# Causal attention, 16 heads of 8: four PSUM banks for the maximum pass, and scores head by head in a ring of three

## What was changed

The maximum pass gets a ring of four banks. The score buffer becomes a ring of three banks, each with one head of one unit. TensorE fills one bank (score and masks of one head) and signals it, then the other head's; ScalarE takes two exponentials of up to 512 columns where it took one of up to 1024, each released on its own. The counts that are waited for are doubled accordingly. In the model that lays out the order, a unit's scores are offered once the first of the two exponentials of the unit before is done, where they were offered once the whole exponential two units before was done.

```diff
--- before.py
+++ after.py
@@ -55,7 +55,8 @@
 HALF = 64
 NEG = -3.0e38
 
-P1_BANKS = 3
+P1_BANKS = 4
+S2_BANKS = 3
 SEGMENT = 64
 BACK_LOADS = 4
 KEEP_WARM = [18, 10]
@@ -101,8 +102,8 @@
             if before < len(scored): offers.append((max(pe, room+HOP, scored[before]+LANDING if n >= 3 else 0), 1, "piece"))
         if turn in split: offers.append((max(pe, room+HOP, split[turn]+HOP, rows.get(turn-2, 0)), 0, "turn"))
         e, p = len(scored), len(summed)
-        if e < len(UNITS) and len(exps) > e-2:
-            ready = exps[e-2] if e >= 2 else 0
+        if e < len(UNITS) and len(exps) > e-2 and (len(exps) > e-1 or e < 1):
+            ready = exps[e-1]-110-0.833*unit_cols(e-1)[1] if e else 0
             k = CHUNK_NO[UNITS[e][:2]]
             if UNITS[e][2] or k in rows: offers.append((max(pe, ready+HOP, rows.get(k, 0)), 2, "scores"))
         if 2*p+1 < len(exps):
@@ -150,7 +151,7 @@
                 continue
             if e == len(scored): break
             if e >= N_PROBS and len(summed) <= (e-N_PROBS)//2: break
-            scalar = max(scalar, scored[e]+HOP, summed[(e-N_PROBS)//2]+HOP if e >= N_PROBS else 0)+110+1.667*unit_cols(e)[1]
+            scalar = max(scalar, scored[e]+HOP, summed[(e-N_PROBS)//2]+HOP if e >= N_PROBS else 0)+2*(110+0.833*unit_cols(e)[1])
             exps.append(scalar)
             scalar_order.append(("exp", e))
             if LAST_UNIT[UNITS[e][:2]] == e: due.append(CHUNK_NO[UNITS[e][:2]])
@@ -248,7 +249,7 @@
         total = sb("total", [P, 2, SEGMENT]); inverse = sb("inverse", [P, 2, SEGMENT])
         normed = sb("normed", [P, 2, QB]); bias = sb("bias", [P, 1])
         p1 = ps("p1", [P, P1_BANKS, QB])
-        s2 = ps("s2", [P, 2, 2, QB])
+        s2 = ps("s2", [P, S2_BANKS, QB])
         acc = ps("acc", [P, QB])
         s_zero = sem("buffers_zeroed"); s_item = sem("p1_filled"); s_free = sem("p1_read")
         s_nm = sem("negmax_ready"); s_split = sem("negmax_split")
@@ -267,7 +268,7 @@
         @block.sync
         def _(sp):
             def load(n, part):
-                if n >= 3 and part == 0: sp.wait_ge(s_scores, LAST_UNIT[CHUNKS[4*(n-3)+3]]+1)
+                if n >= 3 and part == 0: sp.wait_ge(s_scores, 2*LAST_UNIT[CHUNKS[4*(n-3)+3]]+2)
                 head_rows.load(sp, n, part)
             def max_rows(k):
                 n, b = CHUNKS[k]
@@ -370,9 +371,10 @@
             for kind, x in SCALAR_ORDER:
                 if kind == "exp":
                     _, w = unit_cols(x)
-                    act.wait_ge(s_scores, x+1)
                     if x >= N_PROBS: act.wait_ge(s_pv, (x-N_PROBS)//2+1)
-                    act.activation(probs[:, x%N_PROBS, :, 0:w], s2[:, x%2, :, 0:w], ACT.Exp).then_inc(s_exp, 1)
+                    for h in range(2):
+                        act.wait_ge(s_scores, 2*x+h+1)
+                        act.activation(probs[:, x%N_PROBS, h, 0:w], s2[:, (2*x+h)%S2_BANKS, 0:w], ACT.Exp).then_inc(s_exp, 1)
                 else:
                     act.wait_ge(s_pv, LAST_UNIT[CHUNKS[x]]//2+1)
                     if x >= 2: act.wait_ge(s_out[x%2], 16*copies(x-2, x%2))
@@ -408,19 +410,19 @@
                 f, w = unit_cols(e)
                 k, u = CHUNK_NO[n, b], n%3
                 if t == 0: pe.wait_ge(s_rows[k%2], 32*(k//2+1))
-                if e >= 2: pe.wait_ge(s_exp, e-1)
                 for h in range(2):
-                    mm = pe.matmul(s2[:, e%2, h, 0:w], kb[head(h), u, t*P:(t+1)*P], qb[head(h), u, b*QB+f:(b+1)*QB], start=True, stop=True)
-                if t >= 4*b:
-                    for part in range(2):
-                        for h in range(2):
-                            mm = pe.matmul(s2[:, e%2, h, 0:P], c.ident_halves[head(h), part, :], c.mask_k[head(h), part, :], start=False, stop=True, skip_group_check=True)
-                mm.then_inc(s_scores, 1)
+                    unit = 2*e+h
+                    if unit >= S2_BANKS: pe.wait_ge(s_exp, unit+1-S2_BANKS)
+                    mm = pe.matmul(s2[:, unit%S2_BANKS, 0:w], kb[head(h), u, t*P:(t+1)*P], qb[head(h), u, b*QB+f:(b+1)*QB], start=True, stop=True)
+                    if t >= 4*b:
+                        for part in range(2):
+                            mm = pe.matmul(s2[:, unit%S2_BANKS, 0:P], c.ident_halves[head(h), part, :], c.mask_k[head(h), part, :], start=False, stop=True, skip_group_check=True)
+                    mm.then_inc(s_scores, 1)
             def pv(p):
                 n, b, t0 = UNITS[2*p]
                 k = CHUNK_NO[n, b]
                 if t0 == 0 and k: pe.wait_ge(s_copy, k)
-                pe.wait_ge(s_exp, 2*p+2)
+                pe.wait_ge(s_exp, 4*p+4)
                 if t0 == 0 and b == 0:
                     for strip in (1, 3):
                         pe.matmul(acc[32*strip:32*strip+HD+1, :], zeros[:, 0:HD+1], zeros[:, :], start=True, stop=True)
@@ -440,7 +442,7 @@
                     mm = pe.matmul(p1[:, j%2, SEGMENT*k:SEGMENT*(k+1)], pick_segment[:, k, :], inverse[:, j%2, :], start=True, stop=True)
                 mm.then_inc(s_wide, 1)
             def warm(many):
-                for _ in range(many): pe.matmul(s2[:, 0, 0, :], zeros[:, 0:P], zeros[:, :], start=True, stop=True)
+                for _ in range(many): pe.matmul(s2[:, 0, :], zeros[:, 0:P], zeros[:, :], start=True, stop=True)
             def project(j):
                 pe.wait_ge(s_norm, j+1)
                 if j: pe.wait_ge(s_ctx, j)
```

## The computation

```python
# B=1, S=2048, D=128, H=16, HD=8
q, k, v = split(xn @ qkv_w + qkv_b)                    # per head: 2048 x 8
scores = einsum('bhqd,bhkd->bhqk', q, k) / sqrt(HD)
scores = where(k_pos > q_pos, -inf, scores)            # second layer: plus slope * (k_pos - q_pos)
attn_w = softmax(scores, axis=-1)
attn = einsum('bhqk,bhkd->bhqd', attn_w, v)
out = attn @ out_w + out_b
...   # then norms, feed-forward parts and experts, which the change leaves alone
```

## The kernel as it stood

| what | us |
|---|---|
| median of three runs | 2161.04 |
| the profiled execution's own time | 2162.24 |
| its span in the trace | 2160.4 |
| PE busy over the span | 1861.9 (86%) |
| DVE busy | 1379.2 (64%) |
| ACT busy | 1038.9 (48%) |
| exponentials of the attention, L375, 640 instructions, busy | 538.6 |
| maxima of the attention, L335 and L334, 1280 pieces, busy | 484.3 and 232.2 |
| granted TensorE clock, 200 to 300 us | 0.95 |
| PE, DVE, ACT busy in the 100 us from 200 to 300 us | 94.69, 90.76, 71.09 |

### Profiler output for the unedited kernel

The page is one execution under the profiler, slowest core; times in us unless marked ns, Lnnn a source line. Parts: engine busy times, 40 slices in busy tenths (PEclk is TensorE's granted clock), DMA queues, the critical chain, the costliest instruction groups (busy, mean ns, idle before and its releaser), DMA issues. The chain is left out here.

```text
span 2160.4 us, 31234 instructions
## 1 busy us (share of the span) xinstructions
PE 1861.9 (86%) x10758; PEld 907.8 (42%) x10758; DVE 1379.2 (64%) x3566; ACT 1038.9 (48%) x1717; POOL 103.2 (5%) x198
## 2 busy tenths in 40 slices
PE   5499999997964877999999697589999997699998
PEld 3122232233333335777773333122232334466665
DVE  3589898973942575565657434589898973434443
ACT  4257676774444342434340324257676773333332
POOL 0100000000000000000000001000000000111110
PEclk9689999998986898999999698589999997799999
DMA  3211111001001030000000001211111001111110
GB/s 111 76 50 54 41 38 38 26 32 48 0 0 46 0 122 16 1 1 1 1 1 1 1 1 35 62 44 57 41 40 40 26 32 48 70 53 49 64 38 20
DMA packets 54953, 77.06 MB, mean 36 GB/s; under 512 B 12408, under 2 KB 36528, under 8 KB 53392
## 3 DMA queue, kind: packets, MB, share of 16 engines
q1 hardware_dynamic: 53944, 73.63, 10.8%
q10 hardware_dynamic: 864, 1.57, 0.2%
HBM read 46.54 MB, written 28.38 MB: 35 GB/s over the span
## 5 line engine op out<-in xcount | busy, mean ns | idle before, releaser
L375 ACT ACTIVATE att_probs<-att_s 128x1024 f32<-128x1024 f32 (+3 forms) x640 | 538.6, 900 | 298.8 <-PE att_s L413 190.5
L335 DVE TENSOR_REDUCE att_pmax<-att_p 128x1 f32<-128x512 f32 x768 | 484.3, 683 | 60.1 <-PE att_p L400 55.3
L400 PE MATMUL att_p<-kb,qb 64*128 64x512 bf16 (+3 forms) x1280 | 357.2, 378 | 47.0 <-DVE att_pmax L335 25.6
L432 PE MATMUL att_acc<-att_probs,vb 128*9 128x512 f32 (+3 forms) x2560 | 319.1, 553 | 0.0
L413 PE MATMUL att_s<-qb,kb 64*128 64x512 bf16 (+3 forms) x1280 | 272.8, 371 | 32.7 <-DMA qb<-att_turned 27.7
L400 PEld LDWEIGHTS att_p<-kb,qb 64*128 64x128 bf16 x1280 | 97.3, 95 | 410.1 <-DVE att_pmax L335 231.4
L334 DVE CUSTOM_DVE_ANT_0 att_masked<-att_p,consts 128x128 bf16<-128x128 f32 (+3 forms) x512 | 232.2, 484 | 38.3 <-PE att_p L400 37.0
L1419 DVE TENSOR_TENSOR exp_hidden<-exp_silu,exp_b_ps 128x512 f32<-128x512 f32 x128 | 87.9, 687 | 160.9 <-PE exp_b_ps L1332 158.7
L1134 ACT ACTIVATE moa_probs<-moa_s_ps,moa_negmax 128x512 f32<-128x512 f32 x128 | 87.8, 697 | 202.4 <-DVE moa_negmax L1104 202.4
L1383 ACT ACTIVATE exp_silu<-exp_a_ps 128x512 f32<-128x512 f32 x128 | 76.5, 598 | 176.8 <-PE exp_a_ps L1332 176.8
L1075 PE MATMUL moa_acc<-moa_turned,values 128*128 128x128 f32 x1024 | 143.5, 284 | 4.7 <-DVE moa_turned L1094 3.0
(11 more groups left out here) (219 smaller groups left out, 2544.1 us busy)
## 6 DMA issues: line engine op xcount, KB each, us to landing
o_parts<-att_o_sb SPq DMA_DIRECT2D x62, 256.0 KB, 2.4
exp_gates<-gate_rows SPq DMA_DIRECT2D x8, 1024.0 KB, 5.9
band<-near_band SPq DMA_DIRECT2D x8, 512.0 KB, 4.2
exp_w_sb<-in_L_ffn_w SPq DMA_DIRECT2D x16, 256.0 KB, 2.8
att_strips<-o_parts SPq DMA_DIRECT2D x12, 256.0 KB, 3.7
near<-band SPq DMA_DIRECT2D x16, 192.0 KB, 3.7
kb<-k_rows SPq DMA_DIRECT2D x28, 96.0 KB
qb<-q_rows SPq DMA_DIRECT2D x28, 96.0 KB
```

The source lines that it names most:

```text
L335: else: dve.tensor_reduce(place, p1[:, bank, 0:w], AX.X, ALU.max).then_inc(s_free, 1)
L375: act.activation(probs[:, x%N_PROBS, :, 0:w], s2[:, x%2, :, 0:w], ACT.Exp).then_inc(s_exp, 1)
L400: mm = pe.matmul(p1[:, bank, 0:w], qb[head(h), u, i*P:(i+1)*P], kb[head(h), u, k0:k0+w], start=True, stop=True)
L432: mm = pe.matmul(acc[strip:strip+HD+1, f:QB], vb[:, 2*n+h, t, :], probs[:, e%N_PROBS, h, 0:w], start=(t == 0 or (t == 1 and b > 0)), stop= ...
```

## Forecast, written ahead of the run

VectorE was taken to set the attentions' pace, with the score refill loop slower on diagonal units. About 25 us lost against 15 gained made net 10 an attention, 20 in all: 2181 us, range 2137 to 2222.

## Measured

The kernel now needs 6.1% more time.

The changed kernel took 2291.7 us (median of four runs, 2288.69 to 2305.51) against 2161.47 us for the kernel before on the same chip: a ratio of the means of 1.0613, 95% interval 1.0568 to 1.0657. It is 6% slower, 130 us.

What follows compares the result with a forecast made beforehand.

Steps and rivals of the forecast that it cites:

- The kernel gets slower, through the refill loop of the score pass: Score pass: exponential, refilling matmul and TensorE's delay tighten to 0.60 + 0.41 + d a unit; slower by over 0.2%, chance 0.56.
- The fourth bank saves VectorE 15 us an attention: Maximum pass: three filled banks bridge 2.05 us, not 1.37, giving back about 15 of 24 us of waits for pieces.
- TensorE's delay d costs about 0.3 us a unit: Score refill: TensorE's delay before refilling, about 0.3 us from half-finished value products; up to 0.36 us keeps VectorE's pace.
- VectorE's pace is 1.37 us a unit: Both attentions: VectorE sets the pace, two pieces of 512 columns at 0.683 us each, 1.37 us per whole unit.
- The score pass ends after VectorE, about 25 us more: End of each attention: the score pass falls behind and finishes after VectorE, adding about 25 us against 15 gained.
- Two exponentials cost 2 x 602 ns in place of 1030: ScalarE, score pass: a whole unit costs 2 x 602 ns instead of 1030 ns, which 82.1 us of waits could hide.
- The masks of one head no longer beside the other's cost 20 us of TensorE an attention: 128 diagonal units: serial masks cost TensorE 0.15 to 0.2 us each, about 20 us an attention, making the loop slower than VectorE.
- The order laid out anew might fit value products between the refills: Rival: d stays under 0.3 us, VectorE keeps the pace, about 2138 us; faster by over 0.2%, chance 0.35.

## Looking back

### Why the prediction was right in its direction and wrong in its size

The main cause of the outcome is the score ring of three banks refilled two heads at a time. A unit's second bank comes free only when the first exponential of the unit before ends, and by the order both heads are refilled then; one exponential, 0.6 us, is all that ScalarE has to go on with, and TensorE's value product alone lasts 1.05 us. The score pass fell behind the maximum pass and ran on alone for 123 us at the end of the first attention, where it had run on for 27. The number that shows it: with the score ring at four banks, three for the maximum pass, and the refill offered to the order as in the kernel before, the same exponentials and matmuls, head by head, took 2145.04 us; with the score ring left at three and only the fourth maximum bank taken away the kernel took 2287.36 us. The condition of the order alone, put back with the ring still of three, brought 47 of the 130 us back (2244.38 us).

Point by point:

- *The kernel gets slower, through the refill loop of the score pass.* Right. With each head's refill placed in the order by itself, on the same three banks, it took 2184.11 us in place of 2291.7: 108 of the 130 us came back.
- *The fourth bank saves VectorE 15 us an attention.* The size came out near, the value did not. VectorE's last unmasked piece of the first attention started at 444.3 us, at 458.6 with the fourth bank taken away again, and at 470.1 in the kernel before: 14 of the 26 us are the bank's (11 in the second attention), the other 11 to 12 came with the shorter score ring, probably because a slower score pass asks less of TensorE. As waits for pieces between 100 and 450 us the bank took away only 5 us: 13.4 with it, 18.5 without. But the score pass was the later one, and without the fourth bank the kernel took 2287.36 us, no more than with it. Subtracting this gain from the loss was an error: two passes that end at different times don't add up, the later one sets the end.
- *TensorE's delay d costs about 0.3 us a unit and pieces somewhat more, so the loop is about as slow as VectorE (1.37 us) on whole units.* This is the step that failed. Between 100 and 440 us of the changed kernel's trace, with both passes running, consecutive units of 512 columns start on ScalarE 1.54 us apart on the mean (140 of them; 1.14 us in the kernel before); less 0.60 for the exponential and 0.41 for the matmul that is a delay of 0.53 us where 0.36 was what the loop could bear. I had counted half a value product met at every second request, 0.3 us a unit, and that part fits: the distances alternate between 1.86 and 1.21 us on the mean, 0.65 us more every second time (the product itself took 1.05 us in the stretches read, not 1.24). The other 0.20 us a unit, for pieces and all else ahead of a refill, is what I had left without a number. The order lets pieces go before a refill: putting the scores first brought 78 us back (2214.19 us). A fourth bank, with its room for more pieces, is not needed for the loss, which stayed without it (2287.36 us).
- *VectorE's pace is 1.37 us a unit.* True of whole units only. Over all 320 units the maximum pass, masked pieces included, took 377 us (73.0 to 449.8), 1.18 us a unit, so the score pass at 1.51 us over its mix was falling behind. The comparison with 1.37 hid most of the lag: against it, 1.54 us is 0.17 too slow, against the 1.14 us at which the same units followed each other in the kernel before it is 0.40.
- *The score pass ends after VectorE, about 25 us more.* The term of the sum that was mis-sized: the distance between the two ends grew from 27 to 123 us, by 96. Less the 26 us by which the maximum pass ended earlier it is the 70 us that an attention lost, where I had 10. Once alone, the pass did not run at ScalarE's speed either: 2.60 us for two units with 2.07 us of work, since TensorE placed the value product ahead of the refill.
- *Two exponentials cost 2 x 602 ns in place of 1030.* Too dear. Back to back, four exponentials of 512 columns took 2.07 us in the changed kernel, 0.52 us each. The Trainium skill, "ScalarE: Activation LUTs", section "What ACT_TABLE_LOAD costs", puts an activation with immediate operands at 186 ns and 0.833 ns a column, and says that back-to-back ones overlap by about 93 ns; worked out from that, the estimate is 612 ns alone and 520 ns in a row. The trace agrees with both within 2% (602 and 517 ns).
- *The masks of one head no longer beside the other's cost 20 us of TensorE an attention.* Too dear, and not seen in the time. TensorE was busy with masks for 104.2 us of the span where it had been 89.6, 7 us more an attention. The kernel with four score banks has the same serial masks and the same 1280 exponentials, and took 0.991 of the kernel before.
- *The order laid out anew might fit value products between the refills, and the kernel be faster.* It did not; I gave this way, faster by over 0.2%, a chance of 0.35. When the order was told to place refills as early as before, with the ring still of three, TensorE stood 36.5 us of 350 waiting for exponentials before its score matmuls, and the kernel took 2244.38 us.

What stays open: how the loss splits between the order's preference for pieces (78 us back when it was turned round), the pairing (108 us) and the late placing (47 us); the three changes overlap, and their shares don't add. Nor is it shown why three banks refilled one by one still take 0.9% more than the kernel before; score matmuls and masks kept TensorE busy for 460.5 us of that span against 362.4, which is one candidate. Why four score banks, head by head, are 0.9% faster than two double banks was not isolated; VectorE's idle time before its unmasked pieces fell from 60.1 to 36.1 us over the whole span (before the masked ones it rose from 38.3 to 42.5), so some of it was felt there.

### What to carry to other kernels

Count a ring not in banks but in the work that the consumer still has when the refill may begin, and compare that with the longest instruction group that the producer may be in. Here two double banks left one exponential of 1.03 us, three single banks refilled in pairs left one of 0.60, and a group of 1.05 us stood between; four single banks, or three refilled one by one, leave two. The comparison orders these kernels and is no sharp line: 1.03 us is under 1.05 too, and ScalarE waited for scores in the kernel before as well. When two passes share an in-order engine, a bank given to the one that already ends first bought nothing here: look which pass ends last, and at the distance between their ends, before moving buffers. And take a pass's pace over its whole mix of shapes, not from its largest.

### What the runs showed that I had not expected

Halving the exponentials and doubling their number was free once four banks were there (2145.04 us against 2165.5). And the granted clock of TensorE fell after the maximum pass had ended, though TensorE was busy over 85% of the time by its records (window | PE, PEld, DVE, ACT, POOL busy, then the granted clock as a share of full speed):

```profile
440.00:450.00 10.00, 9.31 (x79) 3.00 (x75) 9.88 (x38) 6.82 (x16) 0.41 (x2) 1.00 0.07 28
450.00:460.00 10.00, 8.58 (x74) 2.69 (x73) 0.27 (x2) 6.31 (x17) 0.40 (x2) 0.77 0.08 29
460.00:470.00 10.00, 8.66 (x32) 0.93 (x33) 0.00 (x0) 6.25 (x13) 0.00 (x0) 0.50 0.07 26
470.00:480.00 10.00, 8.52 (x57) 1.70 (x49) 0.00 (x0) 6.70 (x14) 0.00 (x0) 0.87 0.01 2
480.00:490.00 10.00, 7.43 (x56) 1.59 (x54) 0.00 (x0) 7.79 (x18) 0.00 (x0) 1.00 0.07 26
```

Before the fall TensorE's records were busy 9.31 us of 10, in it 8.58 and 8.66. At 460 to 470 us the clock was 0.50, the lower of the two levels (1.2 GHz), and at 480 us it was back at 2.4 GHz. In between the cycle of two units took 3.72 us (exponentials starting at 464.65 and 468.37 us) in place of 2.60. The means of 0.77, 0.50 and 0.87 amount to some 17 us at the lower level, and 17 x (1 - 2.60/3.72) is 5 us, an estimate of what the dip cost. The 123 us behind the maximum pass are not explained by it.
